# State matmuls behind the whole z projection, and a state recurrence by one copy and eight small instructions, in a Mamba-2 layer

## The chip, the cores and the metric

One core of a Trainium2 chip (trn2) runs the whole kernel. The metric is the device time of one execution in microseconds. Engines: TensorE (PE; its weight loads are listed as PEld), VectorE (DVE), ScalarE (ACT), GpSimd (POOL) and the queue that issues the transfers (SP).

## The reference

One layer: a Mamba-2 block with a residual and a layer norm, then an MLP with LoRA, again with a residual and a layer norm. What matters here is the block's chunked state scan (the reference uses chunks of 32 tokens; the kernel computes the same function with chunks of 128):

```python
zxbcdt = hidden_states @ in_proj_w.T          # gate z, x, B, C, dt
...
Y_diag = jnp.einsum('bhcij,bcjhd->bcihd', Gm * L, xs)
decay_states = jnp.exp(A_cumsum[..., -1:] - A_cumsum)
states = jnp.einsum('bckhn,bhck,bckhd->bchdn', B, decay_states, xs)
...
new_states = jnp.einsum('bhzc,bchdn->bzhdn', decay_chunk, states)
states = new_states[:, :-1]
...
Y_off = jnp.einsum('bckhn,bchdn,bhck->bckhd', C, states, state_decay)
y = (Y_diag + Y_off).reshape(b, l + pad, NH, HD) + D_res
...
y = y * jax.nn.silu(gate)
```

Sizes: 2 sequences of 512 tokens, width 512, 128 heads of 64, 8 groups, state size 128. So there are 4 chunks of 128 tokens in each sequence, and a state is carried into the last three.

## The kernel before, in words

The inner width of 8192 is cut into 64 tiles of 128 (two heads each), 8 tiles to each of the 8 groups. A loop `Fori(0, GROUPS - 1)` runs over seven groups, and the eighth is written out behind it; within `group(g, last)` an inner loop over `j` from 1 to 7 works on one tile for each pass, and the eighth tile is written out. After a group's tiles come eight chunks of its output projection. Every engine has its own hand-written instruction list, and semaphores alone tie them together; a wait stops everything behind it on that engine.

For tile n TensorE (lines 405 to 708) does, in this order: `project_x` of the tile after it (24 matmuls of 512 columns into `px`), `turn(n)` (8 transposes of x into `pw`), `project_z` (21 of the 24 matmuls of z into `pz`), `states(n)` (6 matmuls of 128x128, `B_tok` by `xsd`, into `pw`; their records are two for each), `project_z_end` (the last three z matmuls; the last of them signals `pe_z`), `diag(n)` (16 matmuls into `pd`) and `off(n)` (6 matmuls, the carried part: S by C, into `pw` again). The projections use three matmuls with operands split in a high and a low part. `off` waits for the whole recurrence, `rec` at `done(5 * (n + 1))`.

VectorE for tile n (lines 1015 to 1065): `times_g` (L by G, for each of two heads), `x_dt` (xs, out of PSUM), `taps_x` of the tile after it (three convolution taps; the first waits for ScalarE's `first_tap`), `recur(n)`, `y_direct(n)` (waits for `diag`), `silu_z`, `silu_x` and `y_carried(n)` (e2 by the carried part; waits for `off`). `recur` (lines 1027 to 1049) makes the states S of three chunks for both sequences in five instructions of 256 columns: S1 = P0 * decay, S0 = P0, S1 = S1 + P1, S2 = S1 * decay, S2 = S2 + P2, where P is `pw_st` in PSUM and the decay `dec` is broadcast over the 64 columns of a head.

ScalarE for each pass: `first_tap`, `split_x` (`wx_hi`), `wo_split`, `tanh_x` (`thx`, behind the taps), `split_z` (`wz_hi`, behind `pe_z`), `tanh_z`, `decay_args` (16 instructions on L, behind `diag`), `decay_exps` (`dec`, `w_st`, then L for each head) and `decay_start` (`e2`, which waits for `e2_free`). GpSimd: `low_x` (`wx_lo`), `exponents` (`a_col`, `w_exp`), `low_z` (`wz_lo`, behind `wz_hi`), `low_o` (`wo_lo`), `summed` (y in `yt`, behind `y_carried`; it gives `e2_free`), `x_decayed` (`xsd`) and `gated`. SP loads weights and the cumulated decays `Ab` for the tile after next.

Of the kernel before, what the change touches and what calls it, by code (L numbers as in the profile page):

```python
# [23 lines left out]
ALU = mybir.AluOpType  # L24
# [4 lines left out]
P = 128  # L29
HID = 512  # L30
KH = HID // P
BATCH, LEN = 2, 512
# [22 lines left out]
def done(n):  # L55
    return n + 1
# [12 lines left out]
def build(nc, hT_d, h_d, wpair_d, wdt_d, convx_d, convc_d, dtb_d, alog_d, D_d, nw_d, wo_d, const_d,  # L69
          w1T_d, w3T_d, w2T_d, base_d, fac_d, out_d):  # L70
    with ExitStack() as ctx:
# [347 lines left out]
        def _(e):  # L419
# [24 lines left out]
            def project_z(m, n_z, n_c):  # L444
                e.wait_ge(wz_hi_ok, done(m + 1))
                e.wait_ge(wz_lo_ok, done(m + 1))
                e.wait_ge(z_ok, done(n_z))
                e.wait_ge(tapsc, done(3 * n_c))
                project(pz, wz_hi, wz_lo, steps=STEPS[:-1])
# [41 lines left out]
            def states(n):  # L491

                e.wait_ge(xsd_ok, done(n + 1))
                e.wait_ge(xs_ok, done(n + 1))
                for b in range(BATCH):
                    for c in range(NST):
                        mm = e.matmul(pw_st[:, b, c, :], B_tok[:, b, c, :], xsd[:, b, c, :],  # L497
                                      start=True, stop=True)
                mm.then_inc(pe_st, 1)
# [11 lines left out]

            def off(n):

                e.wait_ge(rec, done(5 * (n + 1)))
                for b in range(BATCH):
                    for c in range(NST):
                        t = (b * CPB + c + 1) * P
                        mm = e.matmul(pw_st[:, b, c, :], S[:, b, c, :], CT[:, t:t + P], start=True, stop=True)  # L518
                mm.then_inc(pe_off, 1)
# [47 lines left out]
            def group(g, last):  # L567
                m0, n0 = g * (TPG + 1), g * TPG

                e.wait_ge(x_ok, done(m0 + 1))  # L570
                e.wait_ge(ms_ok, done(g * CH))
                e.wait_ge(e2_off, done(n0))
                e.wait_ge(dt_cp, done(4))
                for c in range(CH):
                    mm = e.transpose(pw[:, c, :], xT[:, c * P:(c + 1) * P], ident)
                mm.then_inc(pe_tb, 1)
                project_z(m0 + 1, n0, g + 1)
                project_z_end()
                e.wait_ge(btok_ok, done(g + 1))
                e.wait_ge(c_ok, done(g + 1))  # L580
                for c in range(CH):
                    mm = e.matmul(pw[:, c, :], xT[:, c * P:(c + 1) * P], CT[:, c * P:(c + 1) * P], start=True, stop=True)
                mm.then_inc(pe_g, 1)

                def wait_turn(k):
                    e.wait_ge(x_ok, done(m0 + k + 2))
                    e.wait_ge(g_ok, done(g + 1))
                    e.wait_ge(e2_off, done(n0 + k))

                with e.Fori(1, TPG) as j:  # L590
                    n = n0 + j - 1
                    project_x(m0 + 1 + j)
                    wait_turn(j - 1)
                    turn(n)
                    project_z(m0 + 1 + j, n0 + j, g + 1)
                    states(n)
                    project_z_end()
                    diag(n)
                    off(n)
                n = n0 + TPG - 1  # L600
                if not last:
                    project_x(m0 + TPG + 1)
                wait_turn(TPG - 1)
                turn(n)
                if not last:
                    project_z(m0 + TPG + 1, n0 + TPG, g + 1)
                states(n)
                if not last:
                    project_z_end()
                diag(n)  # L610
                off(n)
                if last:
                    e.wait_ge(m_bhi, done(1))
                    e.wait_ge(m_blo, done(1))
                    e.wait_ge(taps, done(3 * PAIRS))
                    e.wait_ge(z_ok, done(TILES))
                    lora_13(0, merge_ps0[0])
                    lora_2(0, P, merge_ps0[1])
                if not last:
                    project_x(m0 + TPG + 2)  # L620
                e.wait_ge(wo_hi_ok, done(n + 1))
                e.wait_ge(wo_lo_ok, done(n + 1))
                e.wait_ge(e2_off, done(n + 1))
                e.wait_ge(y_diag, done(n + 1))
                for c in range(CH):
                    q = g * CH + c
                    out_chunk(g, q, c, c % 2)
                    if c % 2 == 0:

                        e.wait_ge(ms_ok, done(q))  # L630
                        squares(q, 0)
                        squares(q + 1, 1)
                    if last and c >= 3:
                        turn_h(c - 3, (0, 1))
# [75 lines left out]
        def _(e):  # L710
# [54 lines left out]
                a.then_inc(l_relu, 1)  # L765

            def decay_exps(n):
                e.wait_ge(rec, done(5 * n))
                e.activation(dec[:, :, :], Ab[:, :, P - 1::P].rearrange("p h c -> p c h"), ACT.Exp).then_inc(dec_ok, 1)
                e.wait_ge(wexp_ok, done(n + 1))  # L770
                e.wait_ge(xsd_ok, done(n))
                e.activation(w_st[:, :, :], w_exp[:, :, :], ACT.Exp).then_inc(wst_ok, 1)
                e.wait_ge(l_relu, done(n + 1))
                for h in range(HPT):
                    e.activation(L[:, h, :, :], L[:, h, :, :], ACT.Exp, scale=-1.0).then_inc(l_ok, 1)  # L775
# [191 lines left out]
        def _(e):  # L967
# [59 lines left out]
            def recur(n):  # L1027

                e.wait_ge(pe_st, done(n + 1))
                e.wait_ge(pe_off, done(n))  # L1030
                e.wait_ge(dec_ok, done(n + 1))
                d4 = dec[:, :, :].rearrange("p (b c) h -> p b c h", b=BATCH)

                def heads(t):
                    return t.rearrange("p b (h d) -> p b h d", h=HPT)

                def decayed(c, before):
                    e.tensor_tensor(heads(S[:, :, c, :]), heads(before),
                                    d4[:, :, c, :].unsqueeze(3).to_broadcast([P, BATCH, HPT, HD]),
                                    ALU.mult).then_inc(rec, 1)  # L1040

                decayed(1, pw_st[:, :, 0, :])
                e.tensor_copy(S[:, :, 0, :], pw_st[:, :, 0, :]).then_inc(rec, 1)
                e.wait_ge(rec, done(5 * n + 1))
                e.tensor_tensor(S[:, :, 1, :], S[:, :, 1, :], pw_st[:, :, 1, :], ALU.add).then_inc(rec, 1)
                e.wait_ge(rec, done(5 * n + 3))
                decayed(2, S[:, :, 1, :])
                e.wait_ge(rec, done(5 * n + 4))
                e.tensor_tensor(S[:, :, 2, :], S[:, :, 2, :], pw_st[:, :, 2, :], ALU.add).then_inc(rec, 1)

            def y_direct(n):

# [495 lines left out]
```

## Time and profile before

| | |
|---|---|
| median of 3 runs | 1825.15 us (1824.90 to 1825.88) |
| the profiled execution | 1824.19 us |
| its span, first to last instruction | 1822.4 us |
| mean granted TensorE clock | 0.99 |
| busy: TensorE, VectorE | 97%, 76% |
| busy: ScalarE, GpSimd | 62%, 40% |

The page gives for each engine the busy share of the span, and lists the costliest groups of instructions. A timeline row gives the start in us from the span's start, the length, the engine, the line, the operation with output and inputs, and in brackets the idle time ahead of it with what ended it. A row with x2 or more joins instructions that follow each other; a row's length reaches to the end of the last, and an instruction can start a little before the one ahead of it on its engine has ended.

### The profile page before, as it was taken

The numbers are of one execution on the slowest core, as the hardware profiler recorded it, in microseconds if no ns is written. First come the engines' busy times: TensorE is split into PE (matmuls) and PEld (weight loads), VectorE is DVE, ScalarE is ACT, GpSimd is POOL, SyncE is SP. The second block draws the span as 40 slices with busy tenths as digits, with TensorE's granted clock in tenths as the row PEclk, the third lists the DMA queues.
The fourth block names the chain that finished last, engine by engine and source line by source line (L and its number), as shares of the span: only waits on it lengthen the run. The fifth ranks groups of instructions, "written<-read, shape, count | busy, mean of one in ns | idle before, by whom it ended". The sixth has DMA issues, their size and how long they took to land.

```text
span 1822.4 us, 32928 instructions
## 1 busy us (share of the span) xinstructions
PE 1764.4 (97%) x10359; PEld 1480.5 (81%) x10359; DVE 1393.5 (76%) x1505; ACT 1127.3 (62%) x2125; POOL 721.7 (40%) x696
## 2 busy tenths in 40 slices
PE   5999999999999999999999999999999999799998
PEld 4788788888888788878888888888887888678877
DVE  6788868886888868886888688877888688874444
ACT  2788638873788458854887378837885488432221
POOL 1266215641456135522653156414661256223310
PEclk8999999999999999999999999999999999799999
DMA  4332113320333023311331123202330233102201
GB/s 142 103 111 104 58 35 105 113 81 6 109 101 116 8 69 121 98 40 51 104 121 58 35 90 111 98 6 86 110 115 17 74 99 107 47 16 78 80 19 41
DMA packets 58054, 140.42 MB, mean 77 GB/s; under 512 B 7120, under 2 KB 18672, under 8 KB 49840
## 3 DMA queue, kind: packets, MB, share of 16 engines
q1 hardware_dynamic: 58032, 140.13, 23.3%
q8 instruction: 13, 0.21, 0.0%
q14 instruction: 9, 0.07, 0.0%
HBM read 137.49 MB, written 2.62 MB: 77 GB/s over the span
## 4 chain that ended last, share of the span: by engine, by line
PE 76%; issue 11%; DVE 7%; POOL 4%; ACT 1%; DMA 0%; DVEq 0%; POOLq 0%; SPq 0%; ACTq 0%
PE pz L432 7%; PE pz L434 7%; PE pz L433 7%; PE px L432 7%; PE px L434 7%; PE px L433 7%; PE pd L508 6%; PE pw L518 4%; PE pw L497 4%; PE pd L531 4%; PE pd L533 4%; PE pd L532 4%; PE pw L488 3%; DVE ysum L1091 2%; DVE u L980 1%
## 5 line engine op out<-in xcount | busy, mean ns | idle before, releaser
L763 ACT ACTIVATE L<-Ab,a_col 128x128 f32<-128x128 f32 x1024 | 306.9, 389 | 13.4 <-POOL a_col L1383 5.7
L980 DVE SCALAR_TENSOR_TENSOR u<-px,convx,u 128x1022 f32<-128x1022 f32 (+2 forms) x216 | 276.2, 1279 | 26.1 <-DVE u L980 10.0
L432 PE MATMUL pz<-hT_hi,wz_hi 128*128 128x512 f32 (+1 forms) x664 | 272.6, 411 | 0.9 <-DVE u L980 0.9
L432 PE MATMUL px<-hT_hi,wx_hi 128*128 128x512 f32 (+1 forms) x664 | 267.5, 403 | 0.9 <-DVE u L980 0.8
L434 PE MATMUL px<-hT_hi,wx_lo 128*128 128x512 f32 (+1 forms) x664 | 261.0, 393 | 0.0
L434 PE MATMUL pz<-hT_hi,wz_lo 128*128 128x512 f32 (+1 forms) x664 | 260.8, 393 | 0.0
L433 PE MATMUL pz<-hT_lo,wz_hi 128*128 128x512 f32 (+1 forms) x664 | 259.7, 391 | 0.0
L433 PE MATMUL px<-hT_lo,wx_hi 128*128 128x512 f32 (+1 forms) x664 | 259.0, 390 | 0.0
L1016 DVE TENSOR_TENSOR L<-L,G 128x1024 f32<-128x1024 f32 x128 | 168.5, 1355 | 89.8 <-ACT L L775 89.8
L531 PE MATMUL pd<-wo_hi,y_hi 128*128 128x512 f32 x512 | 205.1, 401 | 4.1 <-DVE y_lo L1079 4.1
L294 POOL TENSOR_TENSOR xsd<-xs,w_st 128x384 f32<-128x384 f32 x126 | 102.0, 831 | 252.7 <-DVE xs L1022 252.7
L533 PE MATMUL pd<-wo_hi,y_lo 128*128 128x512 f32 x512 | 201.0, 393 | 0.0
L532 PE MATMUL pd<-wo_lo,y_hi 128*128 128x512 f32 x512 | 200.7, 392 | 0.0
L743 ACT ACTIVATE thx<-u 128x1024 f32<-128x1024 f32 x72 | 76.3, 1059 | 175.2 <-DVE u L980 175.2
L1396 POOL TENSOR_TENSOR yt<-yt,e 128x768 f32<-128x768 f32 x56 | 104.0, 1857 | 170.0 <-DVE e L1062 170.0
L1466 POOL TENSOR_TENSOR rstd<-ms,halfneg 128x1 f32<-128x1 f32 x64 | 35.1, 549 | 340.9 <-DVE ms L1097 340.9
L434 PEld LDWEIGHTS px<-hT_hi,wx_lo 128*128 128x128 f32 (+1 forms) x664 | 124.5, 187 | 29.1
L434 PEld LDWEIGHTS pz<-hT_hi,wz_lo 128*128 128x128 f32 (+1 forms) x664 | 124.5, 188 | 28.9
L433 PEld LDWEIGHTS px<-hT_lo,wx_hi 128*128 128x128 f32 (+1 forms) x664 | 124.8, 188 | 25.0
L432 PEld LDWEIGHTS px<-hT_hi,wx_hi 128*128 128x128 f32 (+1 forms) x664 | 124.9, 188 | 24.6 <-issue 1.1
L433 PEld LDWEIGHTS pz<-hT_lo,wz_hi 128*128 128x128 f32 (+1 forms) x664 | 125.1, 188 | 22.8
L432 PEld LDWEIGHTS pz<-hT_hi,wz_hi 128*128 128x128 f32 (+1 forms) x664 | 125.0, 188 | 22.7 <-DVE u L980 1.1
(166 smaller groups left out, 3654.2 us busy)
## 6 DMA issues: line engine op xcount, KB each, us to landing
Ab<-acum_scr SPq DMA_DIRECT2D x64, 1024.0 KB, 4.7
wx_raw<-in_wpair SPq DMA_DIRECT2D x73, 256.0 KB, 3.0
wz_raw<-in_wpair SPq DMA_DIRECT2D x73, 256.0 KB, 3.1
wo_raw<-in_wo SPq DMA_DIRECT2D x64, 256.0 KB, 2.6
wx_raw<-in_w1T SPq DMA_DIRECT2D x10, 256.0 KB, 2.9
wz_raw<-in_w3T SPq DMA_DIRECT2D x10, 256.0 KB, 2.9
wo_raw<-in_w2T SPq DMA_DIRECT2D x10, 256.0 KB, 3.0
y<-in_hT SPq DMA_DIRECT2D x4, 512.0 KB, 6.5
```

Source lines behind the costliest of these rows:

```text
L294: i = e.tensor_tensor(xsd[:, b, :, :].rearrange("p c (h d) -> p c h d", h=HPT), xs[:, b * CPB:b * CPB + NST, :].rearrange("p c (h d) -> p ...
L432: e.matmul(ps[0:rows, b, :], w_hi[:, k, 0:rows], hT_hi[:, k, t], start=(k == 0), stop=False)
L433: e.matmul(ps[0:rows, b, :], w_hi[:, k, 0:rows], hT_lo[:, k, t], start=False, stop=False)
L434: mm = e.matmul(ps[0:rows, b, :], w_lo[:, k, 0:rows], hT_hi[:, k, t], start=False, stop=(k == KH - 1))
L508: mm = e.matmul(pd[h * HD:(h + 1) * HD, c, :], xs[:, c, h * HD:(h + 1) * HD], L[:, h, c, :], start=True, stop=True)
L531: e.matmul(po[:, r, :], y_hi[:, r, k, :], wo_hi[:, k, :], start=(k == 0), stop=False)
L532: e.matmul(po[:, r, :], y_hi[:, r, k, :], wo_lo[:, k, :], start=False, stop=False)
L533: mm = e.matmul(po[:, r, :], y_lo[:, r, k, :], wo_hi[:, k, :], start=False, stop=(k == TPG - 1))
L763: a = e.activation(L[:, h, c, :], Ab[:, h, c * P:(c + 1) * P], ACT.Relu, bias=a_col[:, c, h:h + 1], scale=-1.0)
L980: e.scalar_tensor_tensor(u3[:, :, back:LEN], ps[:, :, 0:LEN - back], w(TAPS - 1 - back), u3[:, :, back:LEN], ALU.mult, ALU.add).then_inc(s ...
L1016: e.tensor_tensor(L[:, h, :, :], L[:, h, :, :], G[:, :, :], ALU.mult).then_inc(gl_ok, 1)
L1396: e.tensor_tensor(yk, yk, ev, ALU.add).then_inc(y_add, 1)
```

## The change

`states(n)` moves behind the last three z matmuls, and these lose their place between states and diag. `off(n)` goes by chunks: two matmuls for each (one for each sequence), with a wait for that chunk's state ahead of each pair. `recur` copies all six states out of PSUM into S with one instruction of 768 columns, and then adds the decayed state of the chunk before in SBUF, head by head: four instructions of 64 columns for chunk 1 and four for chunk 2, with the decay as a pointer scalar (one value for each partition) and a wait ahead of each four. The steps that `rec` counts are 3 for each tile and no longer 5.

```diff
             def off(n):
 
-                e.wait_ge(rec, done(5 * (n + 1)))
-                for b in range(BATCH):
-                    for c in range(NST):
+                for c in range(NST):
+                    e.wait_ge(rec, done(3 * n + 1 + c))
+                    for b in range(BATCH):
                         t = (b * CPB + c + 1) * P
                         mm = e.matmul(pw_st[:, b, c, :], S[:, b, c, :], CT[:, t:t + P], start=True, stop=True)
                 mm.then_inc(pe_off, 1)
...
                     project_z(m0 + 1 + j, n0 + j, g + 1)
+                    project_z_end()
                     states(n)
-                    project_z_end()
                     diag(n)
                     off(n)
...
                 if not last:
                     project_z(m0 + TPG + 1, n0 + TPG, g + 1)
+                    project_z_end()
                 states(n)
-                if not last:
-                    project_z_end()
                 diag(n)
                 off(n)
...
             def decay_exps(n):
-                e.wait_ge(rec, done(5 * n))
+                e.wait_ge(rec, done(3 * n))
...
                 e.wait_ge(dec_ok, done(n + 1))
-                d4 = dec[:, :, :].rearrange("p (b c) h -> p b c h", b=BATCH)
-
-                def heads(t):
-                    return t.rearrange("p b (h d) -> p b h d", h=HPT)
-
-                def decayed(c, before):
-                    e.tensor_tensor(heads(S[:, :, c, :]), heads(before),
-                                    d4[:, :, c, :].unsqueeze(3).to_broadcast([P, BATCH, HPT, HD]),
-                                    ALU.mult).then_inc(rec, 1)
-
-                decayed(1, pw_st[:, :, 0, :])
-                e.tensor_copy(S[:, :, 0, :], pw_st[:, :, 0, :]).then_inc(rec, 1)
-                e.wait_ge(rec, done(5 * n + 1))
-                e.tensor_tensor(S[:, :, 1, :], S[:, :, 1, :], pw_st[:, :, 1, :], ALU.add).then_inc(rec, 1)
-                e.wait_ge(rec, done(5 * n + 3))
-                decayed(2, S[:, :, 1, :])
-                e.wait_ge(rec, done(5 * n + 4))
-                e.tensor_tensor(S[:, :, 2, :], S[:, :, 2, :], pw_st[:, :, 2, :], ALU.add).then_inc(rec, 1)
+                e.tensor_copy(S[:, :, :, :], pw_st).then_inc(rec, 1)
+                for c in range(1, NST):
+                    e.wait_ge(rec, done(3 * n + c))
+                    for b in range(BATCH):
+                        for h in range(HPT):
+                            d = slice(h * HD, (h + 1) * HD)
+                            i = e.scalar_tensor_tensor(S[:, b, c, d], S[:, b, c - 1, d], dec[:, b * CPB + c, h:h + 1],
+                                                       S[:, b, c, d], ALU.mult, ALU.add)
+                    i.then_inc(rec, 1)
```

How the lists move, first on TensorE, in the inner loop's pass, from the end of z to the end of `off` (L432 to L434 are the three matmuls of a projection, L497 `states`, L508 `diag`, L518 `off`):

```order
 L433 MATMUL pz<-hT_lo,wz_hi 128x512
 L434 MATMUL pz<-hT_hi,wz_lo 128x512
+L432 MATMUL pz<-hT_hi,wz_hi 128x512
+L433 MATMUL pz<-hT_lo,wz_hi 128x512
+L434 MATMUL pz<-hT_hi,wz_lo 128x512
 L497 MATMUL pw<-xsd,B_tok 128x128 x6
-L432 MATMUL pz<-hT_hi,wz_hi 128x512
-L433 MATMUL pz<-hT_lo,wz_hi 128x512
-L434 MATMUL pz<-hT_hi,wz_lo 128x512
 L503 ISA
 L508 MATMUL pd<-L,xs 64x128 x16
```

Three z matmuls stand ahead of the states instead of behind them; diag follows the states directly.

On VectorE, between the last tap (L980, L979 in the changed kernel) and `y_direct` (L1055, L1045), before:

```order
L980 SCALAR_TENSOR_TENSOR u<-px,convx,u 128x2x509
L1038 TENSOR_TENSOR S<-pw,dec 128x2x128 [waits chunk_decay_ready,pe_off,pe_states]
L1043 COPY S<-pw 128x2x128
L1044 ISA
L1045 TENSOR_TENSOR S<-S,pw 128x2x128 [waits state_step]
L1046 REGISTER_ALU
L1038 TENSOR_TENSOR S<-S,dec 128x2x128 [waits state_step]
L1048 REGISTER_ALU
L1049 TENSOR_TENSOR S<-S,pw 128x2x128 [waits state_step]
```

and in the changed kernel:

```order
L979 SCALAR_TENSOR_TENSOR u<-px,convx,u 128x2x509
L1031 COPY S<-pw 128x768 [waits chunk_decay_ready,pe_off,pe_states]
L1033 ISA
L1037 SCALAR_TENSOR_TENSOR S<-S,dec 128x64 [waits state_step]
L1037 SCALAR_TENSOR_TENSOR S<-S,dec 128x64 x3
L1033 REGISTER_ALU
L1037 SCALAR_TENSOR_TENSOR S<-S,dec 128x64 [waits state_step]
L1037 SCALAR_TENSOR_TENSOR S<-S,dec 128x64 x3
```

Five instructions, of which four read PSUM, became one that reads PSUM and eight that read only SBUF.

## Rows read from the trace of the kernel before

**Rows 1.** The page: busy us, share of the span and instructions.

```profile
PE 1764.4 (97%) x10359; PEld 1480.5 (81%) x10359; DVE 1393.5 (76%) x1505; ACT 1127.3 (62%) x2125; POOL 721.7 (40%) x696
```

**Rows 2.** Timeline, first tile of a group: end of z, states, recurrence, GpSimd's `wz_lo`.

```profile
660.48 0.39 PE L434 MATMUL pz<-hT_hi,wz_lo 128*128 128x512 f32 x1
660.71 1.50 PE L497 MATMUL pw<-xsd,B_tok 128*128 128x128 f32 x12
662.25 0.42 DVE L1038 TENSOR_TENSOR S<-pw,dec 128x256 f32<-128x256 f32 x1 [0.79 <-PE pw L497]
663.71 1.27 POOL L1373 TENSOR_TENSOR wz_lo<-wz_raw,wz_hi 128x512 fp32r<-128x512 f32 x1 [2.68 <-ACT wz_hi L723]
```

**Rows 3.** Timeline of TensorE, second tile of the group.

```profile
677.39 1.50 PE L497 MATMUL pw<-xsd,B_tok 128*128 128x128 f32 x12
678.65 0.48 PE L432 MATMUL pz<-hT_hi,wz_hi 128*128 128x512 f32 x1
...
679.52 1.97 PE L508 MATMUL pd<-L,xs 128*64 128x128 f32 x32
681.42 1.60 PE L518 MATMUL pw<-CT,S 128*128 128x128 f32 x12
682.78 0.48 PE L432 MATMUL px<-hT_hi,wx_hi 128*128 128x512 f32 x1
```

**Rows 4.** Timeline of VectorE, the same tile.

```profile
674.84 1.28 DVE L980 SCALAR_TENSOR_TENSOR u<-px,convx,u 128x1022 f32<-128x1022 f32 x1
...
678.93 0.42 DVE L1038 TENSOR_TENSOR S<-pw,dec 128x256 f32<-128x256 f32 x1
...
680.51 0.42 DVE L1049 TENSOR_TENSOR S<-S,pw 128x256 f32<-128x256 f32 x1
681.63 1.28 DVE L1055 SCALAR_TENSOR_TENSOR yt<-xT,D_sb,pd 128x1024 f32<-128x1024 f32 x1 [0.71 <-PE pd L508]
...
685.10 0.95 DVE L1062 TENSOR_TENSOR e<-e,pw 128x768 f32<-128x768 f32 x1
687.60 2.67 DVE L1016 TENSOR_TENSOR L<-L,G 128x1024 f32<-128x1024 f32 x2 [1.55 <-ACT L L775]
```

**Rows 5.** Timeline of GpSimd, the same tile.

```profile
680.66 1.28 POOL L1373 TENSOR_TENSOR wz_lo<-wz_raw,wz_hi 128x512 fp32r<-128x512 f32 x1
681.89 1.29 POOL L1378 TENSOR_TENSOR wo_lo<-wo_raw,wo_hi 128x512 f32 x1
686.19 1.86 POOL L1396 TENSOR_TENSOR yt<-yt,e 128x768 f32<-128x768 f32 x1 [3.01 <-DVE e L1062]
```

**Rows 6.** Timeline of ScalarE, the same tile: e2, then the first tap.

```profile
671.74 1.68 ACT L781 ACTIVATE e<-Ab 64x768 f32<-64x768 f32 x2
673.45 1.21 ACT L729 ACTIVATE u<-px,convx 128x1024 f32<-128x1024 f32 x1
```

**Rows 7.** Timeline of VectorE in the output chunks ahead of that group.

```profile
642.42 0.96 DVE L1009 COPY B_tok<-pw 128x768 f32<-128x768 f32 x1
...
614.66 0.75 DVE L1101 SCALAR_TENSOR_TENSOR acc<-pd,rstd,acc 128x512 f32<-128x512 f32 x1 [0.74 <-POOL rstd L1466]
615.33 1.21 DVE L1087 TENSOR_TENSOR y_lo<-y,y_hi 128x1024 fp32r<-128x1024 f32 x1
```

**Rows 8.** Timelines of GpSimd and VectorE: a group's last tile, the last tile of all.

```profile
782.57 1.29 POOL L1378 TENSOR_TENSOR wo_lo<-wo_raw,wo_hi 128x512 fp32r<-128x512 f32 x1
...
783.14 1.81 DVE L995 SCALAR_TENSOR_TENSOR xT<-thx,u 128x1024 f32<-128x1024 f32 x1
...
1555.35 3.42 DVE L1016 TENSOR_TENSOR L<-L,G 128x1024 f32<-128x1024 f32 x2
...
1555.51 2.18 POOL L1378 TENSOR_TENSOR wo_lo<-wo_raw,wo_hi 128x512 fp32r<-128x512 f32 x1 [0.97 <-ACT wo_hi L789]
```

**Rows 9.** Windows (us, busy by engine, granted clock third from the end); then TensorE's timeline.

```profile
1549.00:1550.00 1.00, 0.00 (x0) 0.00 (x0) 0.99 (x2) 1.00 (x5) 0.00 (x0) 0.50 0.35 133
...
1550.13 1.94 PE L488 MATMUL pw<-const,xT 128*128 128x128 f32 x8 [3.17 <-DVE e L1062]
```

## Prediction

> **What bounds the kernel now.** I read the busy shares first, then the timeline of one tile on each engine, then rows that price what the change adds. TensorE is busy 97% of the span [rows 1], so time can be won only from its few gaps, and is lost wherever it has to wait. A tile of the loop takes 16.68 us: its state matmuls start at 660.71 us in the first tile of this group and at 677.39 us in the second [rows 2, 3]. Within the tile TensorE runs the state matmuls, the last three of z (678.65 to 679.52), diag, carried (from 681.42) and the next x projection (682.78), without a wait [rows 3].
>
> Beside TensorE runs a second loop that is nearly as long: VectorE's taps (from 674.84), the recurrence (678.93 to 680.93), `y_direct` (681.63, after 0.71 us of idle), the rest to the end of `y_carried` (686.05) [rows 4]; GpSimd adds y (686.19, 1.86 us) [rows 5]; this frees `e2`, so that ScalarE fills it (1.71 us from start to start) and takes the first tap (another 1.39 us to the taps) [rows 6, 4]; the taps take 4.09 us. The reader is to see how little room it has: from the start of `y_direct` to the next recurrence it needs 4.42 + 0.14 + 1.86 + 0.10 + 1.71 + 1.39 + 4.09 = 13.71 us, the 0.10 us being my estimate for a signal from GpSimd to ScalarE, by the 0.14 us from VectorE to GpSimd. With the recurrence of 2.00 us that is 15.71, under 16.68.
>
> **The change, part by part.**
>
> 1. *Order on TensorE.* The last three z matmuls took 0.87 us between other work; behind the other 21 they take three pitches of 0.23 (660.48 to 660.71 [rows 2]), 0.69 us. The diag matmuls keep a start-up of 0.09 us behind the states. So TensorE needs 0.09 us less in a tile (0 to 0.18). z ends 1.3 us earlier, which helps nobody in the steady tile: ScalarE is waiting for the taps then. The states end 0.69 us later. In the first tile the recurrence began 0.04 us after the states' 1.50 us [rows 2]; so with states from 678.08 it now begins at 679.62, not 678.93.
>
> 2. *Length of the recurrence.* Five instructions of 256 columns took 2.00 us. Now there is one copy of 768 columns out of PSUM, 0.96 us by the same shape at line 1009, plus 0.04 for the wait. Then eight instructions of 64 columns with a pointer scalar. None is in the trace. An instruction with a pointer scalar and 512 columns holds VectorE for 0.67 us (614.66 to 615.33) [rows 7]; the columns take 0.533 of that (1.04 ns each, from the recurrence's 0.42 us for 256 and 0.96 us for 768), so 0.13 is fixed, and 64 columns come to 0.20 us. A chunk of four: 3 × 0.20 + 0.28 + 0.04 = 0.92. Together 1.00 + 0.92 + 0.88 = 2.80 us. The low bound halves the fixed part (the five steps of before spent 0.13 us each beyond their columns, with three waits among them): 0.14 us each, 2.34 in all; the high bound is 0.28 us each, nothing overlapped, 3.3 in all. I take 0.20, the row with the pointer.
>
> 3. *The read port.* Before, four of the five recurrence steps read at most one tile from SBUF beside PSUM. All eight new ones read two from SBUF. When GpSimd is working, that matters here: an instruction with two SBUF inputs and 1024 columns takes 1.21 us (`y_lo`, at 615.33 [rows 7]), but `silu_x`, of the same size, started at 783.14 while GpSimd ran `wo_lo` from 782.57 to 783.86, took 1.81 us, ending just one length of streaming behind GpSimd. At 1555.51 it is the reverse: GpSimd came 0.16 us after VectorE, took 2.18 us in place of 1.29, and then held VectorE's second instruction up, 3.42 us for two [rows 8]. Whoever starts first seems to have the port for its whole instruction, and they alternate. GpSimd runs `wz_lo` from 1.73 us after the taps end and `wo_lo` behind it, until 4.25 us after [rows 5], because both hang on ScalarE's tanh of the same taps. The recurrence starts at the same moment as they do in the steady tile, so its small steps meet them: four pass before `wz_lo`, the fifth waits till 3.0, the sixth till 4.25, the rest follow, and the recurrence ends at 4.75 us instead of 2.80. The bounds are 0 and the full 2.5 us of both instructions; I take 1.95.
>
> 4. *TensorE's wait.* Carried matmuls of the last chunk would start 4.15 us after the states' start (1.26 states, 0.09, 1.90 diag, 0.90 for two chunks). They get the last chunk at 1.54 + 4.75 + 0.05 = 6.34. A wait of 2.19 us less the 0.09 makes TensorE's loop 18.78 us. The waits chunk by chunk save only that the first two pairs run ahead. Queued behind them on TensorE is the next x projection, so all of it counts.
>
> 5. *The second loop.* 4.75 + 13.71 = 18.46. But `times_g`, which idled 1.55 us for L [rows 4], now finds L ready when `y_carried` ends, so it takes the port ahead of GpSimd's y and holds that for about 0.9 us: 19.3 us. This loop is then the longest: +2.6 us a tile.
>
> 6. *Ends of a group.* In the first tile `wz_lo` runs from 663.71 [rows 2] and `wo_lo` until 666.25; six small steps are left after it, and TensorE waits about 1.9 us net. In the last tile `wo_lo` runs to 783.86 [rows 8]; the recurrence ends at 784.6, `y_direct` starts 2.9 us later, of which 0.6 comes back where `silu_x` no longer collides. TensorE comes to the output projection before its `y_lo`, which hangs on that chain, is there, so 2.3 us counts.
>
> Sum: a full group 1.9 + 6 × 2.6 + 2.3 = 19.8, seven of them 138.6; the last group, whose last tile has no z and an idle GpSimd, 17.5. Together 156 us on the profiled execution's own 1824.2 (span 1822.4): 1980; the median of the runs stands 1 us higher, **1981 us**.
>
> **The rivals.**
>
> *Half blocked.* The small steps slip in between `wz_lo` and `wo_lo`, so that one GpSimd instruction stops them and not two. For it: they are far shorter than anything seen to be blocked. The recurrence takes 3.5 us; `times_g` and y still collide, in part; about +0.8 us a tile and 1.1 at a group's end: 56 × 0.8 + 8 × 1.1 = 54, 1879 us.
>
> *No blocking.* Only lengths count, 2.80 us. The last chunk comes at 1.54 + 2.80 + 0.05 = 4.39 against 4.15: a wait of 0.24 less 0.09 is +0.15 in 56 tiles, 8.4 us; the last tile of 7 groups +0.8, 5.6 us. The second loop with 16.5 us stays below. 1839 us. Against it stand the two collisions [rows 8].
>
> *The clock.* Waits of 2.2 to 2.5 us in every tile may drop TensorE's clock. When it stood idle for 3.17 us before 1550.13, the granted clock of the last of these microseconds was already 0.50, that is 1.2 GHz and not 2.4 [rows 9]. A stretch of some 3 us at half clock loses 1.6 us, of which 0.5 is slack; in half or all of 50 tiles +28 to +55, on top of the forecast: up to 2036 us. Against it: TensorE works without a pause for the other 16 us of each tile. The Trainium skill (TensorE: Matmul & The Clock Gate, HAM oscillation) describes a kernel in which every burst of matmuls began throttled because of the wait ahead of it; by that rule the time would be 2036; its waits were longer, and no stretch of this trace has a short one in each tile.
>
> *Faster.* If a small step costs 0.14 us and no port blocks, the recurrence takes 2.34 us, the last chunk is there at 3.93, ahead of its turn at 4.15, and the gain of part 1 stands alone: 56 × 0.09 is 5 us, less 7 × 0.3 at the groups' ends, about 1822; with 0.18 a tile, 1817 us. It decides at 2.56 us from the copy's start to the last step's end. The Trainium skill (VectorE: DVE Perf Modes, the errata on a fixed extra latency) gives 58 cycles at 0.96 GHz beside one for each column out of SBUF, and 120 out of PSUM: by it eight steps and the copy take 1.94 us, under that point, and the time would be this rival's 1817 to 1822, where the sum has 1981. The pointer's row and the collisions speak against it.
>
> **How the numbers follow.** Forecast 0.58, its own range 1930 to 2040; half blocked 0.17; no blocking 0.14; the clock's dearer form 0.05 beyond 2040; faster 0.03 and hidden altogether 0.03. About 0.2% (3.6 us) is what a measurement of this kernel can tell from no change. Hence faster 0.03, same 0.03, slower 0.94. The range reaches down to the unblocked case and up over most of the clock's: 1836 to 2045 us; forecast, half and no blocking fill it, and about 0.1 is left out.
>
> **What would show it.** Of the changed profile: the copy at 0.96 us; small steps at about 0.28 us where GpSimd is idle, and some of over 1 us in each tile where it is not; their line's mean well over 0.28. A wait of TensorE on the recurrence in nearly every tile, 2.2 to 2.5 us for the third pair of carried matmuls. The tile at 19 to 19.4 us. GpSimd's y at 2.5 us and more in place of 1.86. The granted clock still 1.00 in the tile loop. Wrong: no small step over 0.3 us (then no blocking, 1839), or a TensorE that waits nowhere (then faster). Right in the time but wrong in the cause would be long small steps with GpSimd idle.

## The result, and the profile after

The changed kernel takes 2039.86 us (median of 5 runs, 2037.37 to 2041.89), the kernel before beside it 1825.15 (1824.47 to 1825.88): ratio 1.1173, 95% interval 1.1160 to 1.1187. It is slower by 215 us, where the forecast had 156 (1981 us); 2040 lies at the upper edge of the range of 1836 to 2045. The profiled execution's span is 2038.1 us, its mean granted TensorE clock 0.95 where it was 0.99.

The page of the changed kernel (busy us, share of the span, instructions; then two groups of instructions: busy us, mean ns of one, idle time before it and its releaser):

```profile
PE 1881.8 (92%) x10359; PEld 1557.4 (76%) x10359; DVE 1529.5 (75%) x1761; ACT 1126.7 (55%) x2125; POOL 830.4 (41%) x696
...
L1037 DVE SCALAR_TENSOR_TENSOR S<-S,dec 128x64 f32<-128x64 f32 x512 | 222.6, 495 | 4.6
...
L1386 POOL TENSOR_TENSOR yt<-yt,e 128x768 f32<-128x768 f32 x56 | 212.5, 3794 | 291.2 <-DVE e L1052 291.2
```

TensorE fell from 97% [rows 1] to 92%: it waits. But it is also busy for 117 us more with the same 10359 matmuls, so many of them ran slower. The small steps take 495 ns in the mean, and GpSimd's y takes 3.79 us in the mean of its 56, where it took 1.86 [rows 5]. What lies behind the mean of 495 is in the same line's minimum, median and maximum in ns:

```profile
L1037 DVE SCALAR_TENSOR_TENSOR S<-S,dec x512: 270/280/1353, 78.6 to 1774.5; 128x64 f32<-128x64 f32 x171
```

Half of the steps take 0.28 us or less and some take over 1.3. Now one tile of the loop, the second of a group, VectorE's timeline:

```profile
764.32 0.95 DVE L1031 COPY S<-pw 128x768 f32<-128x768 f32 x1
765.30 3.76 DVE L1037 SCALAR_TENSOR_TENSOR S<-S,dec 128x64 f32<-128x64 f32 x8
768.99 1.27 DVE L1045 SCALAR_TENSOR_TENSOR yt<-xT,D_sb,pd 128x1024 f32<-128x1024 f32 x1
...
772.45 0.94 DVE L1052 TENSOR_TENSOR e<-e,pw 128x768 f32<-128x768 f32 x1
773.31 2.35 DVE L1015 TENSOR_TENSOR L<-L,G 128x1024 f32<-128x1024 f32 x2
...
780.56 1.28 DVE L979 SCALAR_TENSOR_TENSOR u<-px,convx,u 128x1022 f32<-128x1022 f32 x1 [1.20 <-ACT u L728]
...
784.88 0.96 DVE L1031 COPY S<-pw 128x768 f32<-128x768 f32 x1 [0.20 <-PE pw L497]
```

GpSimd's in the same tile:

```profile
766.09 1.27 POOL L1363 TENSOR_TENSOR wz_lo<-wz_raw,wz_hi 128x512 fp32r<-128x512 f32 x1 [2.48 <-ACT wz_hi L722]
767.32 1.27 POOL L1368 TENSOR_TENSOR wo_lo<-wo_raw,wo_hi 128x512 f32 x1
773.53 3.83 POOL L1386 TENSOR_TENSOR yt<-yt,e 128x768 f32<-128x768 f32 x1 [4.94 <-DVE e L1052]
```

and TensorE's, from the carried matmuls (L518) on:

```profile
765.32 0.71 PE L518 MATMUL pw<-CT,S 128*128 128x128 f32 x4 [0.37 <-DVE S L1031]
766.23 0.71 PE L518 MATMUL pw<-CT,S 128*128 128x128 f32 x4 [0.20 <-DVE S L1037]
769.12 0.73 PE L518 MATMUL pw<-CT,S 128*128 128x128 f32 x4 [2.18 <-DVE S L1037]
...
771.30 0.63 PE L432 MATMUL px<-hT_hi,wx_hi 128*128 128x512 f32 x1
...
773.51 0.40 PE L432 MATMUL px<-hT_hi,wx_hi 128*128 128x512 f32 x1
```

The reader is to see three things. The eight steps span both `wz_lo` and `wo_lo`: from the copy's start to the last step's end it is 765.30 + 3.76 − 764.32 = 4.74 us, and TensorE stands still for 2.18 us before the third pair. The y that begins while VectorE is in `times_g` (L1015) ends at 777.36, 3.83 us after it began. And the matmuls behind the pause last 0.63 us where the later ones last 0.40. The windows, each of 1 us, say why (granted clock third from the end):

```profile
768.00:769.00 1.00, 0.00 (x0) 0.00 (x0) 1.00 (x4) 1.00 (x5) 0.59 (x1) 1.00 0.00 0
769.00:770.00 1.00, 0.88 (x5) 0.67 (x5) 1.00 (x2) 1.00 (x4) 0.00 (x0) 0.84 0.24 47
770.00:771.00 1.00, 1.00 (x3) 0.81 (x4) 1.00 (x2) 1.00 (x5) 0.00 (x0) 0.50 0.67 217
...
774.00:775.00 1.00, 1.00 (x6) 0.83 (x5) 1.00 (x2) 0.00 (x0) 1.00 (x1) 1.00 0.00 0
```

The clock was full (2.4 GHz) while TensorE stood idle, and half (1.2 GHz) in the stretch behind it. The fall came after the third pair had begun at 769.12: 0.84 in the window from 769 to 770 means half clock from about 769.7 on. The window of 773 to 774 shows 0.95, and the three between them 0.50: 0.16 + 3 × 0.50 + 0.05 = 1.7 us of full-speed work lost in this tile.

Only eight of the 64 tiles look like this one. In 37 others the copy starts as soon as the states are there and `wz_lo` comes sooner behind it (from 786.38, 1.50 us after the copy's start, where it was 1.77). Then three small steps pass it and not four. The fourth, the last of chunk 1, is held up too, and TensorE's pause falls into two, here in the tile after:

```profile
787.82 0.71 PE L518 MATMUL pw<-CT,S 128*128 128x128 f32 x4 [0.43 <-DVE S L1037]
789.64 0.77 PE L518 MATMUL pw<-CT,S 128*128 128x128 f32 x4 [1.11 <-DVE S L1037]
```

The clock falls behind these as well: in 49 of the 64 tiles in all, and each time 1.7 us of full-speed work are lost. It did not fall in the first tile of seven groups, with waits of 0.7 to 0.9 and 0.2 us, nor in the last tile of seven, with one of 0.8.

A tile was 16.68 us nearly throughout. From copy to copy it is now 19.63 us for the first tile of a group, 20.5 for the others (764.32 to 784.88 above). A group is 26.7 us longer: 2.95 in its first tile, 6 × 3.8 in the next ones, 1.0 around the output projection. Eight times that is 214 us.

### The profile page after: what moved, and what is told of

Same layout as the page of the kernel before. It is cut to its first block, busy times and chain, and to the rows that moved or that the text cites. A ratio compares the mean times of both kernels' runs of the same rounds, so it can differ in the third digit from the quotient of the medians.

```text
span 2038.1 us, 33240 instructions
## 1 busy us (share of the span) xinstructions
PE 1881.8 (92%) x10359; PEld 1557.4 (76%) x10359; DVE 1529.5 (75%) x1761; ACT 1126.7 (55%) x2125; POOL 830.4 (41%) x696
## 4 chain that ended last, share of the span: by engine, by line
PE 64%; DVE 17%; issue 12%; POOL 4%; ACT 2%; DVEq 1%; DMA 0%; POOLq 0%; ACTq 0%; SPq 0%
PE px L432 8%; PE px L434 7%; PE px L433 7%; DVE S L1037 7%; PE pz L434 6%; PE pz L432 6%; PE pz L433 6%; PE pw L497 4%; PE pd L531 4%; PE pd L533 3%; PE pd L532 3%; PE pw L488 2%; DVE S L1031 2%; DVE ysum L1081 2%; PE pw L518 2%
## 5 line engine op out<-in xcount | busy, mean ns | idle before, releaser
L979 DVE SCALAR_TENSOR_TENSOR u<-px,convx,u 128x1022 f32<-128x1022 f32 (+2 forms) x216 | 276.1, 1278 | 96.0 <-ACT u L728 77.4
L1386 POOL TENSOR_TENSOR yt<-yt,e 128x768 f32<-128x768 f32 x56 | 212.5, 3794 | 291.2 <-DVE e L1052 291.2
L432 PE MATMUL px<-hT_hi,wx_hi 128*128 128x512 f32 (+1 forms) x664 | 304.1, 458 | 0.7 <-DVE u L979 0.4
L433 PE MATMUL px<-hT_lo,wx_hi 128*128 128x512 f32 (+1 forms) x664 | 285.7, 430 | 0.0
L434 PE MATMUL px<-hT_hi,wx_lo 128*128 128x512 f32 (+1 forms) x664 | 284.6, 429 | 0.0
L432 PE MATMUL pz<-hT_hi,wz_hi 128*128 128x512 f32 (+1 forms) x664 | 266.8, 402 | 0.9 <-DVE u L979 0.9
L434 PE MATMUL pz<-hT_hi,wz_lo 128*128 128x512 f32 (+1 forms) x664 | 261.0, 393 | 0.0
L518 PE MATMUL pw<-CT,S 128*128 128x128 f32 x768 | 137.5, 304 | 98.0 <-DVE S L1037 95.3
L780 ACT ACTIVATE e<-Ab 64x768 f32<-64x768 f32 x128 | 108.0, 844 | 215.3 <-POOLq L1388 214.6
L1037 DVE SCALAR_TENSOR_TENSOR S<-S,dec 128x64 f32<-128x64 f32 x512 | 222.6, 495 | 4.6
L518 PEld LDWEIGHTS pw<-CT,S 128*128 128x128 f32 x768 | 99.6, 190 | 131.8 <-DVE S L1037 117.5
L1021 DVE TENSOR_TENSOR xs<-pw,dt_tok 128x1024 f32<-128x1024 f32 x64 | 78.4, 1225 | 134.3 <-PE pw L488 134.3
L432 PEld LDWEIGHTS px<-hT_hi,wx_hi 128*128 128x128 f32 (+1 forms) x664 | 143.6, 216 | 40.5 <-issue 10.0
L433 PEld LDWEIGHTS px<-hT_lo,wx_hi 128*128 128x128 f32 (+1 forms) x664 | 145.6, 219 | 30.1
```

The costliest lines, as they stand in the source:

```text
L432: e.matmul(ps[0:rows, b, :], w_hi[:, k, 0:rows], hT_hi[:, k, t], start=(k == 0), stop=False)
L433: e.matmul(ps[0:rows, b, :], w_hi[:, k, 0:rows], hT_lo[:, k, t], start=False, stop=False)
L434: mm = e.matmul(ps[0:rows, b, :], w_lo[:, k, 0:rows], hT_hi[:, k, t], start=False, stop=(k == KH - 1))
L780: a = e.activation(e2[d, :, :].rearrange("p (b c) n -> p b (c n)", b=BATCH)[:, :, P:LEN], Ab[d, h, :].rearrange("p (b t) -> p b t", b=BATC ...
L979: e.scalar_tensor_tensor(u3[:, :, back:LEN], ps[:, :, 0:LEN - back], w(TAPS - 1 - back), u3[:, :, back:LEN], ALU.mult, ALU.add).then_inc(s ...
L1037: i = e.scalar_tensor_tensor(S[:, b, c, d], S[:, b, c - 1, d], dec[:, b * CPB + c, h:h + 1], S[:, b, c, d], ALU.mult, ALU.add)
```

## The experiments

All times are medians of interleaved runs against the kernel before, which stood at 1825.09 us beside e1 to e4, at 1825.02 beside e5 to e8 and at 1824.86 beside e9 and e10. The theory to be tested is that of the prediction: it is the two SBUF inputs, and GpSimd at work at that moment, that make the change slow, not the number or smallness of the steps; the rivals are the steps themselves, the order, and the clock.

### e1: small steps with one input from PSUM

The order and the single wait of before; chunk 0 alone is copied, and the eight small steps take their second input straight from PSUM.

```diff
-                e.tensor_copy(S[:, :, :, :], pw_st).then_inc(rec, 1)
+                e.tensor_copy(S[:, :, 0, :], pw_st[:, :, 0, :]).then_inc(rec, 1)
...
                             i = e.scalar_tensor_tensor(S[:, b, c, d], S[:, b, c - 1, d], dec[:, b * CPB + c, h:h + 1],
-                                                       S[:, b, c, d], ALU.mult, ALU.add)
+                                                       pw_st[:, b, c, d], ALU.mult, ALU.add)
```

Expected:

> The order of before, one wait ahead of the carried matmuls, and the recurrence in eight small steps with a pointer scalar, whose second input comes straight from PSUM (the copy takes chunk 0 alone). Port theory: with one SBUF tensor as input nothing meets GpSimd, a small step takes 0.28 us (0.20 from start to start), the recurrence about 2.2 us instead of 2.0, ready before diag ends: no wait on TensorE, 1825 us within 5. Rival, small steps are dear in themselves: steps of 0.4 us and more, recurrence near 4 us, 1900 us or more.

Measured: 1824.72 us, ratio 0.9999 (0.9989 to 1.0008). VectorE's timeline, then the steps' minimum, median and maximum:

```profile
695.62 0.42 DVE L1032 COPY S<-pw 128x256 f32<-128x256 f32 x1
696.08 1.75 DVE L1038 SCALAR_TENSOR_TENSOR S<-S,dec,pw 128x64 f32<-128x64 f32 x8
```

```profile
L1038 DVE SCALAR_TENSOR_TENSOR S<-S,dec,pw x512: 272/276/283, 77.6 to 1560.6; 128x64 f32<-128x64 f32 x171
```

GpSimd's timeline beside them:

```profile
695.42 1.29 POOL L1359 TENSOR_TENSOR wx_lo<-wx_raw,wx_hi 128x512 fp32r<-128x512 f32 x1
...
697.35 1.27 POOL L1364 TENSOR_TENSOR wz_lo<-wz_raw,wz_hi 128x512 fp32r<-128x512 f32 x1
```

Eight small steps with a pointer scalar are 1.75 us, (1.75 − 0.28) / 7 = 0.21 from one to the next, and not one of 512 is longer than 0.283, though `wx_lo` and `wz_lo` overlap them for 0.6 and 0.5 us. Small steps as such cost this kernel nothing that can be measured; what gets them blocked is the second input out of SBUF.

### e2: GpSimd held back

The changed kernel, in which GpSimd's `wz_lo` (and so `wo_lo` behind it) also waits for the tile's recurrence.

```diff
-            def low_z(m):
+            def low_z(m, n=None):
                 e.wait_ge(wz_hi_ok, done(m + 1))
+                if n is not None:
+                    e.wait_ge(rec, done(3 * n))
...
-                    low_z(m + 1)
+                    low_z(m + 1, n)
```

Expected:

> The changed kernel, with one wait more: GpSimd starts wz_lo (and so wo_lo) only when that tile's recurrence is done. Port theory: no step over 0.3 us, recurrence 2.8 us, GpSimd's y ahead of times_g again at 1.9 us, TensorE waits 0.2 to 0.3 us for the last chunk, no fall of the clock in the tile loop: 1835 to 1855 us. Rival, small steps dear in themselves or the order at fault: still above 1950 us.

Measured: 1853.07 us, ratio 1.0151 (1.0134 to 1.0168). The steps, then VectorE and TensorE in one tile:

```profile
L1037 DVE SCALAR_TENSOR_TENSOR S<-S,dec x512: 275/280/286, 79.3 to 1589.0; 128x64 f32<-128x64 f32 x171
```

```profile
708.17 0.96 DVE L1031 COPY S<-pw 128x768 f32<-128x768 f32 x1 [0.35 <-PE pw L497]
709.16 1.78 DVE L1037 SCALAR_TENSOR_TENSOR S<-S,dec 128x64 f32<-128x64 f32 x8
...
706.63 1.50 PE L497 MATMUL pw<-xsd,B_tok 128*128 128x128 f32 x12
708.06 1.97 PE L508 MATMUL pd<-L,xs 128*64 128x128 f32 x32
709.96 1.75 PE L518 MATMUL pw<-CT,S 128*128 128x128 f32 x12
711.73 0.50 PE L432 MATMUL px<-hT_hi,wx_hi 128*128 128x512 f32 x1
```

The same eight SBUF-only steps, with GpSimd out of the way, are all at 0.28 us, and 187 of the 215 us are gone. The recurrence is 709.16 + 1.78 − 708.17 = 2.77 us. The clock does not fall in the tile loop (mean 0.989). The carried matmuls reach from 709.96 to 711.73 where they took 1.36 us from start to start before (681.42 to 682.78 [rows 3]): 0.41 us a tile.

### e3 and e4: one half of the change each

e3 has the new recurrence and the waits chunk by chunk, with the order of before on TensorE:

```diff
                     project_z(m0 + 1 + j, n0 + j, g + 1)
-                    project_z_end()
                     states(n)
+                    project_z_end()
```

e4 has the new order alone, with the old recurrence and its single wait:

```diff
                     project_z(m0 + 1 + j, n0 + j, g + 1)
-                    states(n)
                     project_z_end()
+                    states(n)
                     diag(n)
```

Expected, e3:

> The new recurrence and the waits chunk by chunk, with the order of before on TensorE. Port theory: the recurrence is as long as in the changed kernel (4.7 us) though it begins up to 0.7 us earlier; the second loop over VectorE, GpSimd and ScalarE binds as before: 1990 to 2040 us. Rival, the order is at fault: under 1900 us.

Expected, e4:

> Only the states' matmuls behind all of z; recurrence and single wait of before. States end 0.69 us later, the recurrence of 2.0 us is done 3.59 us after the states' start, against 3.25 when diag ends: a wait of 0.34 less 0.09 in 56 tiles is +14: 1839 us, no fall of the clock. Rival, order at fault: over 1900 us.

Measured: e3 2035.84 us, ratio 1.1152 (1.1134 to 1.1171); e4 1866.92 us, ratio 1.0226 (1.0209 to 1.0243). The recurrence, with its waits, carries 211 of the 215 us alone. e4 missed its number. Its trace, VectorE, then GpSimd and TensorE:

```profile
715.37 1.04 DVE L1037 TENSOR_TENSOR S<-S,dec 128x256 f32<-128x256 f32 x1
...
714.86 1.28 POOL L1372 TENSOR_TENSOR wz_lo<-wz_raw,wz_hi 128x512 fp32r<-128x512 f32 x1
...
716.92 1.60 PE L518 MATMUL pw<-CT,S 128*128 128x128 f32 x12 [0.81 <-DVE S L1048]
```

```profile
L1037 DVE TENSOR_TENSOR S<-S,dec x64: 425/1034/1308, 79.5 to 1603.5; 128x256 f32<-128x256 f32 x64
```

and the same step in the kernel before:

```profile
680.05 0.43 DVE L1038 TENSOR_TENSOR S<-S,dec 128x256 f32<-128x256 f32 x1
```

The old recurrence too has one step whose two inputs (S and the decay) both lie in SBUF. With the states 0.7 us later that step falls into `wz_lo`: 1.03 us in the median where it was 0.42, and TensorE, which waits for all of the recurrence, loses 0.81. In the kernel before it slipped past GpSimd: there `wz_lo` began at 680.66 [rows 5], 0.2 us after the step had ended.

### e5, e6, e7: the clock and y's collision

e5 gives TensorE something to do ahead of the last chunk's wait: six matmuls of 128x128 whose result is overwritten, so the output is the same and there is more work. e6 lets `times_g` wait until GpSimd's y is done. e7 has both.

```diff
                 for c in range(NST):
+                    if c == NST - 1:
+                        for _ in range(6):
+                            e.matmul(pw_st[:, 0, c, :], S[:, 0, 0, :], CT[:, P:2 * P], start=True, stop=True)
                     e.wait_ge(rec, done(3 * n + 1 + c))
```

```diff
+                e.wait_ge(y_add, done(n))
```

(the latter ahead of the first instruction of `times_g`). Expected, e5:

> The changed kernel with six idle matmuls of 128x128 (about 1.3 us, written to the place that chunk 2 overwrites next) ahead of TensorE's wait for chunk 2, so that its longest pause falls from 2.2 to about 0.9 us and the granted clock stays at 1.00. Theory that the second loop (VectorE, GpSimd, ScalarE) binds and the clock costs little: 2015 to 2045 us. Rival, the clock is a main term: below 2000 us.

Expected, e6:

> The changed kernel, with VectorE's times_g waiting until GpSimd has summed y, so that the two don't meet on the read port and y takes 1.9 instead of 3.8 us. Theory that the second loop binds at 4.75 + 13.71 + 1.96: it falls under 18.8 us, TensorE's own loop of about 18.8 to 19.5 us takes over: 1935 to 1995 us. Rival, y's collision is hidden and TensorE's wait alone sets the tile: within 10 us of 2040.

Expected, e7:

> Both edits of the last two runs. With y's collision gone TensorE's loop binds, so the clock should count here: 1940 to 1965 us, 15 to 50 us less than with the times_g wait alone. Rival, the clock costs nothing there either: within 10 us of the run with the times_g wait alone, or above it by what the idle matmuls take.

Measured: e5 2027.68 us, ratio 1.1114 (1.1096 to 1.1133); e6 1984.04, ratio 1.0877 (1.0858 to 1.0895); e7 1997.49, ratio 1.0947 (1.0929 to 1.0966). In e5 the clock is at 0.993 in the mean, and the projection behind the wait runs at full speed; the tile is 20.3 us, and from a group's second tile on VectorE's copy no longer waits for the states. TensorE's timeline there:

```profile
765.58 0.71 PE L521 MATMUL pw<-CT,S 128*128 128x128 f32 x4 [0.84 <-DVE S L1040]
766.32 0.50 PE L432 MATMUL px<-hT_hi,wx_hi 128*128 128x512 f32 x1
```

So the idle matmuls give 12 us back, net of what they cost themselves. At full clock the loop over VectorE, GpSimd and ScalarE sets the tile, with 20.3 us; at the low clock TensorE comes 0.2 us later still, and the rest of its slowness lies beside that loop. In e6 y is back to its old length, and ScalarE's `e2` follows at once:

```profile
750.22 1.85 POOL L1387 TENSOR_TENSOR yt<-yt,e 128x768 f32<-128x768 f32 x1 [5.14 <-DVE e L1053]
...
752.22 2.36 DVE L1016 TENSOR_TENSOR L<-L,G 128x1024 f32<-128x1024 f32 x2 [2.14 <-POOL yt L1387]
...
752.15 1.71 ACT L780 ACTIVATE e<-Ab 64x768 f32<-64x768 f32 x2 [2.08 <-POOLq L1389]
```

e6 gains 56 us. Not all of that is y's own: with the shorter loop the clock also falls in 16 tiles only, where it fell in 49 (mean 0.977 for 0.950). e7 missed: it was expected at 1940 to 1965 and is 13 us slower than e6. Its trace shows the flaw of the filler, not of the theory. With the shorter loop the wait has moved from the third pair to the second, so that the six idle matmuls begin only when chunk 1 is there, and the third pair queues behind them:

```profile
748.51 0.71 PE L521 MATMUL pw<-CT,S 128*128 128x128 f32 x4 [1.40 <-DVE S L1041]
749.05 1.50 PE L517 MATMUL pw<-CT,S 128*128 128x128 f32 x12
750.39 0.61 PE L521 MATMUL pw<-CT,S 128*128 128x128 f32 x4
```

The third pair begins at 750.39, though the last step had ended at 749.36. So e7 does not say what the clock costs once y is out of the way; e6's own trace does. Its copies, and one window between the first two:

```profile
760.08 0.96 DVE L1032 COPY S<-pw 128x768 f32<-128x768 f32 x1 [0.32 <-PE pw L497]
780.67 0.96 DVE L1032 COPY S<-pw 128x768 f32<-128x768 f32 x1 [1.48 <-PE pw L497]
...
767.00:768.00 1.00, 1.00 (x4) 0.81 (x3) 1.00 (x2) 1.00 (x3) 0.00 (x0) 0.50 0.89 324
```

The tile ahead of these, at full clock, took 19.0 us (741.07 to 760.08). This one, in which the clock fell, took 20.6, and the next 18.55 (to 799.22): together 1.1 us more than two of 19.0, or an estimate of 18 us for the 16 falls. TensorE waited 0.43 and 1.10 us in the tile from 741.07 and in the one from 760.08 alike, and the clock fell in the second only.

### e8: the chunk waits alone

The kernel before with its carried matmuls in pairs and a wait ahead of each pair, on values that the recurrence has reached by then (all five steps for the first pair).

```diff
-                e.wait_ge(rec, done(5 * (n + 1)))
-                for b in range(BATCH):
-                    for c in range(NST):
+                for c in range(NST):
+                    e.wait_ge(rec, done(5 * n + (5, 4, 3)[c]))
+                    for b in range(BATCH):
```

Expected:

> The kernel before, with the carried matmuls in pairs by chunk and a wait ahead of each pair; the first wait is for the whole recurrence, the other two for values already reached. In the run in which GpSimd waits the six took 1.77 us to the next matmul, against 1.36 before. If the split of the waits is what costs that: +0.4 us in 62 tiles, 1845 to 1852 us. Rival, waits already met cost nothing: 1823 to 1828 us.

Measured: 1824.63 us, ratio 0.9999 (0.9989 to 1.0009), a miss. I had put e2's 0.41 us to the two more waits themselves. Waits that are met when TensorE comes to them cost nothing here: its timeline is that of before within 0.01 us.

```profile
681.42 1.60 PE L518 MATMUL pw<-CT,S 128*128 128x128 f32 x12
682.78 0.48 PE L432 MATMUL px<-hT_hi,wx_hi 128*128 128x512 f32 x1
```

The 0.41 us of e2 would then be a real wait for chunk 2, which the next two runs test.

### e9 and e10: where the rest of 28 us lies

e10 is e2 with the order of before on TensorE (states ahead of the last three z matmuls). e9 is the other way round: the order of the change and its waits by chunk, but one for chunks 0 and 1 together, with e1's steps. For e9 the states lie chunk by chunk in PSUM, so that the carried matmuls of chunks 0 and 1 write to another bank (here the other half of `pw`) than the one from which chunk 2 is still read; `y_carried` reads them in that order:

```diff
-        pw_st = pw[:, 0:BATCH * NST, :].rearrange("p (b c) n -> p b c n", b=BATCH)
+        pw_st = pw[:, 0:BATCH * NST, :].rearrange("p (c b) n -> p b c n", b=BATCH)
...
                 for c in range(NST):
-                    e.wait_ge(rec, done(3 * n + 1 + c))
+                    if c != 1:
+                        e.wait_ge(rec, done(3 * n + (2 if c == 0 else 3)))
                     for b in range(BATCH):
```

Expected, e9:

> The order of the change (states behind the whole z projection, carried matmuls chunk by chunk), but eight small steps that take their second input from PSUM, so that no step of the recurrence has two SBUF inputs, and only chunk 0 copied; the states lie by chunk in PSUM, so that the carried matmuls of chunks 0 and 1 may write beside a recurrence that still reads chunk 2. It computes the whole reference. The recurrence took 2.2 us in this form with the order of before, so the last chunk should be there about 1.45 + 2.25 = 3.7 us after the states' start, ahead of the 4.1 us at which TensorE comes to it. If the order costs nothing by itself and the chunk waits never bite: 1822 to 1828 us, as before. The part of the prediction that gave the order 0.09 us a tile would say 1820; the run of the order alone with the old recurrence took 1867, and if that was due to the order and not to the one step with two SBUF inputs, this one will come out near 1860 too.

Expected, e10:

> The new recurrence with GpSimd's wz_lo held back until it is done, and carried matmuls chunk by chunk, but the states ahead of the last three z matmuls as in the kernel before. It computes the whole reference. The run with the same wait of GpSimd and the new order took 1853, 28 us over the kernel before. If that rest is TensorE's wait for the last chunk, which came at 711.00 us where the recurrence was done at 710.94, it goes away here, since three z matmuls (0.87 us) stand between states and diag: 1824 to 1832 us. If the rest is what GpSimd's later wz_lo and wo_lo collide with (silu_x took 1.47 us there), it stays: 1845 to 1860 us.

Measured: e9 1823.62 us, ratio 0.9990 (0.9980 to 0.9999); e10 1830.55, ratio 1.0035 (1.0022 to 1.0047). e10 first: with three z matmuls between states and diag, chunk 2 is there in time (the row of carried matmuls is 1.60 us again), and 22.5 of e2's 28 us are gone. The rest is 5.7 us that belong to holding GpSimd back or to the longer recurrence; no run parts the two. TensorE's timeline in e10, then VectorE's in e9:

```profile
698.65 1.97 PE L508 MATMUL pd<-L,xs 128*64 128x128 f32 x32
700.55 1.60 PE L518 MATMUL pw<-CT,S 128*128 128x128 f32 x12
```

```profile
696.24 0.42 DVE L1032 COPY S<-pw 128x256 f32<-128x256 f32 x1 [0.64 <-PE pw L497]
696.70 1.75 DVE L1038 SCALAR_TENSOR_TENSOR S<-S,dec,pw 128x64 f32<-128x64 f32 x8
```

e9 has the later states, two of the three chunk waits and the eight small steps, that is everything in the change but the copy of all chunks, the steps' second SBUF input and one wait, and it is not slower. It is 1.2 us under the kernel before, with an interval that just leaves out 1 and that lies within the 0.2% that I would not call a difference. It also clears up e4: the order cost 42 us there because it carried a step with two SBUF inputs into `wz_lo`.

## Why the prediction held, and where its sizes were off

The direction and the blocking on the read port held; the size was 59 us short. 2040 is the very end of the forecast's own range (1930 to 2040), so that it was met at all is partly luck. By the prediction's own parts:

1. *Order on TensorE*, mis-sized. The later start of the recurrence was right: in e2 it comes 708.17 − 706.63 = 1.54 us after the states. But the gain of 0.09 us a tile is not there. States to diag is 1.43 us in the new order (706.63 to 708.06), not 1.35; in e9, where nothing waits, the whole gain is 1.2 us, or 0.02 a tile.

2. *Length of the recurrence*: 2.80 us forecast, 2.77 without GpSimd (e2); the steps are 0.21 us apart, forecast 0.20. The row with a pointer scalar was the right one to go by. The Trainium skill (VectorE: DVE Perf Modes, the errata on a fixed extra latency) has 58 cycles beside one for each column, at 0.96 GHz; 58 + 64 cycles make an estimate of 0.127 us for a step. The runs show 0.21 from one to the next and 0.28 for a single one, and the measurement decides.

3. *The read port*: right, 4.75 us forecast and 4.74 measured in that tile. In 37 other tiles three steps pass ahead of `wz_lo` and not four, and the recurrence takes 4.71 (784.88 to 785.88 + 3.71). e1 and e2 take away one of the two parties each, the second SBUF input and GpSimd, and either brings every step back to 0.28. So *half blocked* and *no blocking* are out. The Trainium skill (SBUF — State Buffer, Who interferes with whom) says that a VectorE instruction with two SBUF inputs contends with a GpSimd instruction that reads SBUF, and that one with at most one does not, outside the modes in which it uses both ports. The runs agree on both: longest step 1353 ns with S twice from SBUF, 283 ns with one input in PSUM.

4. *TensorE's wait*: 2.19 us forecast and 2.18 measured for the third pair, but only in the eight tiles like the one shown. The prediction wanted 2.2 to 2.5 us in nearly every tile; most have 0.43 ahead of the second pair and 1.11 ahead of the third. Nor do the first two pairs run ahead in the tile shown: they wait 0.37 and 0.20.

5. *The second loop*: the collision was foreseen, its term was mis-sized. From `y_direct` to the next copy it takes 784.88 − 768.99 = 15.89 us, forecast 13.71 + 0.9 = 14.6. I had `times_g` block y until its first instruction was through, by the alternation of [rows 8]. It blocks for both: y takes 3.83 instead of 1.86, so the term is 1.97 and not 0.9. That is 1.07 us a tile, and 0.20 more is a wait for the states at the slow clock; 14.6 + 1.07 + 0.20 = 15.87. A tile is 1.2 us longer than forecast, in some 48 tiles, which is 58 us of the 59 that were missing. e6 takes this collision away and gets 56 us back. It does not get back all of 1.97 a tile: a tile of e6 at full clock is 19.0 us, near the 18.78 forecast for TensorE's own loop, and the copy waits 0.32 us there for the states.

6. *Ends of a group*: 1.9 + 2.3 forecast, 2.95 + 1.0 measured. Their sum is right within 0.3 us, their split is not.

*The clock*: here the prediction erred, and its sum put this term at nothing. It gave this rival 0.05, since TensorE works without a pause for the other 16 us, and it wanted to see the granted clock at 1.00 in the loop. Instead it fell to 0.50 behind the waits, in 49 tiles. The Trainium skill (TensorE: Matmul & The Clock Gate, HAM oscillation) describes a kernel in which each burst of matmuls began at the low clock because of the wait ahead of it. The windows agree in part: behind the pause of 2.18 us the third pair began at full clock, and the low clock set in 0.6 us later. Nor does each such wait bring it on, as e6 shows. The price was off in the other direction: 28 to 55 us was the rival's, 12 are what e5 gives back, as most of the low stretch lies beside the second loop.

The two errors do not add up, as they sit in two loops of nearly one length. With y's real length the second loop is 20.3 us (e5, at full clock). With the 1.7 us of the clock TensorE's own loop is 18.78 + 1.7 = 20.5, the tile that most of the kernel has; how long a tile would be with y as forecast and the clock falling in each is not shown. So 2036 us, that rival's time, is near the measured 2040 by luck: it adds the clock to a sum in which y's collision had half its size.

## What to carry to other kernels

Ask of each VectorE instruction how many of its tensor inputs lie in SBUF, and what GpSimd does at that moment: copying a PSUM operand to SBUF first can make eight 0.28 us steps wait out two GpSimd instructions. An order that only shifts work by 0.7 us is not free either if it moves such a step into GpSimd's work, as e4 shows. When a collision makes one loop longer, price what now starts at once on its way (here `times_g` against y), since it may collide in turn; and when two loops are nearly as long, removing one cause shows only what lies above the other. Look at more than one tile of a loop, too: the pause of 2.18 us stands in eight of 64.

## What was not expected of the hardware

- A waiting GpSimd instruction can lose to two VectorE instructions in a row: y (768 columns, 1.85 us alone) took 3.79 us in the mean of 56, while both halves of `times_g` went through undisturbed, 2.35 us for two. It began 0.22 us after the first of them. In [rows 8] a GpSimd instruction that came 0.16 us after the first lost only to that and then held up the second. What decides between the two is open.
- TensorE's clock fell to 1.2 GHz in a loop that was busy otherwise, behind a pause of 2.18 us and in most tiles behind two of 0.43 and 1.11 us, and stayed low for three full microseconds of work. In e6 the same two short waits stand ahead of tiles in which it fell and of tiles in which it did not; in e5, with waits of 0.3, 0.2 and 0.84 us, it kept full speed in the loop (0.993 in the mean). What decides is open.
- A wait that is already met, between two pairs of matmuls, cost TensorE nothing (e8). A short real wait can hide in a row that lists no idle time: in e2 the carried matmuls are one group of 1.75 us, where they were 1.60.
